# The slot order of a row-maximum pass, shifted by two slots in each step of an attention loop

## The chip, the cores and the metric

The kernel runs on one core of one Trainium2 chip. The metric is device microseconds of one execution. Where a text below says faster or slower, it compares median times of runs on the same chip.

## What is computed

One transformer layer on 1024 tokens of width 512: layer norm with modulation, an attention block with sign weights, a gated residual, a second modulated norm, and a feed-forward block with a shared part and 16 experts of which each token takes two. The change is in the attention, 32 query heads and 8 key/value heads of size 16:

```python
scores = jnp.einsum('bhqd,bhkd->bhqk', q, k) / np.sqrt(HEAD_DIM)
attn = jax.nn.softmax(scores, axis=-1)
out = jnp.einsum('bhqk,bhkd->bhqd', attn, v)
...
x = x + ga * _L0_attn_ref(h, ...)
```

The softmax needs the maximum of each query's row of scores before the exponential.

## The kernel before, in words

**Two passes over the scores.** The work is cut into eight kv groups of four query heads. For each group the scores are computed twice. The main pass computes them with keys on the partitions, so that the probabilities can go straight into the product with V; there a maximum over keys is not to be had cheaply. So a separate maximum pass, one group ahead, computes the scores with queries on the partitions and reduces each row. Its maxima are split into two parts, transposed, and loaded by DMA into two extra rows of `q_ring`, so that the main pass subtracts them within its matmul.

**Steps of the main pass.** A group has 16 steps (8 tiles of 128 keys, for each of two halves of the queries). On TensorE a step is `score` twice (L1351, four matmuls in all; the two of a pair lie on the two halves, or sides, of the partitions, from 0 and from 64), some slots of the maximum pass, `pv` of the step before (L1364, the product with V, eight matmul instructions on all 128 rows), and again some slots. ACT computes the exponential of each score pair (L704, 128 x 1024). POOL loads keys, queries and maxima for later groups and multiplies the output by the inverse sums (`divide`, L504); SP stores and reloads the outputs and sums; DVE inverts the sums (`reciprocals`, L996).

**Slots of the maximum pass.** `PERIOD` (L33) lists 66 slots of a group: 64 units and two transposes of finished maxima (L1345), one for each half. A unit is a matmul (L1341) of 128 queries of one head against 512 keys into one of three PSUM banks, in turn: slot n uses the bank of slot n - 3 and waits until that has been read. `max_unit` (L232) says what unit u works on: side, head, query tile, key half. Four units in a row are a quad: the same tile on both sides and for both key halves. DVE reduces a unit to a column of `mxh` (L956). When the 32 units of a half have been read, DVE combines and splits the maxima (`split_max`, L967 to L985), and the transpose may run. `LEAD` (L35) is how many slots of a group stand ahead of the group before's first step; for group 0 these slots are dealt out, in seven shares (L1010 on DVE, L1410 on TensorE), between the last projections. Later a step takes four slots, and five in steps 5 and 13 (the fifth is there for the transposes).

**Folding.** For the quads named in `FOLDED` (L39), from group 1 on, one side's two units (first and second key half) are replaced. The first becomes a *difference*: the queries times the difference of the two key halves, which lies ready in `k_ring`. ACT takes its relu into SBUF (`fold`, L682, L689). The second becomes a *sum*: DVE adds that relu to the second half's scores and reduces, in one instruction (L952), since max(a, b) = b + relu(a - b). So ACT does one read and DVE one less. `role` (L237) says which unit is which; the difference's bank is free when the relu is done (`above_ready`), and two relu buffers alternate.

With `LEAD` 46 the difference stands in the first place of a step (ahead of PV) and its sum in the third (the first behind PV). ACT takes the relu between the step's two exponentials. Five of the eight quads fold, which is 10 of a period's 16; a plain quad has four reads by DVE.

Of the kernel before, what the change touches and what calls it, by code (L numbers as in the profile page):

```python
# [8 lines left out]
TT = S // P  # L9
# [24 lines left out]
          + [("transpose", 0)] + [("unit", n) for n in range(HALF_UNITS + 2, 2 * HALF_UNITS)])  # L34
LEAD = 46  # L35
FIRST_UNITS = 7
SHARES = 7
assert len(PERIOD) % MAX_BANKS == 0
FOLDED = (0, 1, 3, 5, 6)  # L39
KEYS = S + HALF  # L40
# [12 lines left out]
def build(nc, x, wqkv, wo, qk_scale, v_scale, o_scale, gate, wgu, wd, sgu, sd, c, wmod, out):  # L53
# [7 lines left out]
    with ctx:  # L61
# [170 lines left out]
        def max_unit(u):  # L232

            pair, side = divmod(u, 2)
            return side, pair // TT, (pair // 2) % (TT // 2), pair % 2

        def role(first, kind, u):  # L237

            if kind != "unit":
                return "transpose"  # L240
            u = u % HALF_UNITS
            if first or u % 2 or u // 4 not in FOLDED:
                return "unit"
            return "sum" if u // 2 % 2 else "difference"

# [20 lines left out]
        def step_slots(s):  # L266

            first = LEAD + 4 * s + (s > 5) + (s > 13)
            return [divmod(n, len(PERIOD)) for n in range(first, first + 4 + (s % 8 == 5))]
# [332 lines left out]
        def _(act):  # L602
# [94 lines left out]
            def group(g, first=False, last=False):  # L697
                for s in range(16):
                    for i in range(2):
                        act.wait_ge(scores, g * 32 + (2 * s + i + 1))  # L700
                        if i == 0 and not (first and s < 2):
# [4 lines left out]
                                             ACT.Exp, scale=DH ** -0.5).then_inc(probs_ready, 1)  # L706
                        if i == 0:
                            for ahead, n in step_slots(s):
                                if last and ahead or role(first and not ahead, *PERIOD[n]) != "difference":
                                    continue  # L710
                                fold(g + ahead, n)
                    if s == 0 and not first:
                        read_o(g - 1, 1)
                    if s == 8:
                        read_o(g, 0)

            group(0, first=True)
# [490 lines left out]
        def _(pe):  # L1208
# [170 lines left out]
            def group(g, par, first=False, last=False):  # L1379
# [15 lines left out]
                for s in range(16):  # L1395
                    score(g, par, s, 0, first)
                    score(g, par, s, 1, first)
                    slots(2)
                    if s > 0:
                        pv(g, par, s - 1, first)  # L1400
                    elif not first:
                        pv(g - 1, 1 - par, 15)
                    slots(2)
                    if s % 8 == 5:
                        slots(1)
                slots(len(PERIOD) - done)
# [235 lines left out]
```

## Time and profile before

| what | value |
|---|---|
| runs (us) | 741.23, 744.98, 746.98; median 744.98 |
| profiled execution | 745.29 us, of which the span of the instructions is 743.6 us |
| mean granted clock of TensorE | 0.95 |
| busy, share of the span | PE 90%, PEld 42%, DVE 63%, ACT 52%, POOL 25% |
| chain that ended last, by engine | PE 62%, DVE 14%, DMA 10%, issue 6%, POOL 3%, ACT 2% |

How to read it: the attention loop lies between about 113 and 475 us of the span. PE's busy share is an upper reading, since matmuls are pipelined and their ends are modelled: a matmul that waits for nothing overlaps the one before. DVE and ACT instructions that follow each other closely overlap too, by about a tenth of a microsecond, so start to start is what counts. In the timeline a row merges neighbouring instructions of one kind; its start is that of the first.

### The profile page before, as it was taken

Reading aid. Unit: us, or ns where it says so; the run is one execution under the profiler, and the core shown is the slowest. Engines: PE = TensorE matmul, PEld = TensorE weight load, DVE = VectorE, ACT = ScalarE, POOL = GpSimd, SP = SyncE. Lnnn points to the kernel's source line nnn. Section 1 sums busy time; section 2 is a strip of 40 time slices with the busy share of each in tenths; the row PEclk is TensorE's granted clock in tenths of the full one; section 3 lists DMA queues with packets and bytes.
Section 4 is the critical chain, followed back from the end, with each engine's and each line's share of the span. In section 5 each row is a group of like instructions: output and inputs, shape, how many; then the busy total and the mean of one; then the engine's idle time right before and its main releaser. Section 6 shows DMA issues by size and latency. Waiting matters only on the chain.

```text
span 743.6 us, 10730 instructions
## 1 busy us (share of the span) xinstructions
PE 672.9 (90%) x3189; PEld 311.9 (42%) x3189; DVE 469.3 (63%) x1012; ACT 390.4 (52%) x527; POOL 183.5 (25%) x245
## 2 busy tenths in 40 slices
PE   3998988999999999999996899995999999999991
PEld 2443443333333333333332332332664467767540
DVE  6664897888878888888883683079242245545253
ACT  2751115888888888888885588603410023333220
POOL 2023444132132422222241011045107000000073
PEclk9999897999999999999998799997779999999996
DMA  8676125316142450413358100151205235555273
GB/s 325 288 195 148 47 71 190 124 40 223 50 79 80 101 197 18 107 45 82 80 150 238 35 24 30 38 233 57 113 1 195 87 99 149 163 170 148 94 223 115
DMA packets 44865, 90.23 MB, mean 121 GB/s; under 512 B 16864, under 2 KB 17504, under 8 KB 43168
## 3 DMA queue, kind: packets, MB, share of 16 engines
q1 hardware_dynamic: 22144, 43.36, 18.2%
q0 software_dynamic: 18224, 38.31, 18.1%
q10 hardware_dynamic: 4464, 8.13, 3.1%
q8 instruction: 19, 0.31, 0.2%
q14 instruction: 14, 0.11, 0.1%
HBM read 56.86 MB, written 32.64 MB: 120 GB/s over the span
## 4 chain that ended last, share of the span: by engine, by line
PE 62%; DVE 14%; DMA 10%; issue 6%; POOL 3%; ACT 2%; SPq 1%; POOLq 0%; DVEq 0%; ACTq 0%
PE ps L1212 24%; PE ps L1341 13%; PE ps L1374 13%; DVE mxh L956 7%; PE ps L1360 5%; PE ps L1535 4%; DMA o_d<-r 2%; DMA rt<-o_d 2%; DMA sgu_sb<-in_wqkv 2%; POOL wgu_sb L590 2%; PE ps L1509 2%; DMA k_ring<-k_parts_d 1%; DVE r L952 1%; PE ps L1529 1%; DMA r<-inv_d 1%
## 5 line engine op out<-in xcount | busy, mean ns | idle before, releaser
L704 ACT ACTIVATE rx<-ps 128x1024 f32<-128x1024 f32 x256 | 256.4, 1030 | 71.5 <-PE ps L1360 71.4
L956 DVE TENSOR_REDUCE mxh<-ps 128x1 f32<-128x512 f32 x372 | 239.1, 682 | 32.0 <-PE ps L1341 31.8
L1341 PE MATMUL ps<-k_ring,q_ring 48*128 48x512 f32 x512 | 179.6, 487 | 22.2 <-DVE mxh L956 8.9
L1341 PEld LDWEIGHTS ps<-k_ring,q_ring 48*128 48x128 f32 x512 | 75.9, 190 | 174.3 <-DVE mxh L956 130.0
L1374 PE MATMUL ps<-rx,r 128*32 128x512 f32 x1024 | 140.7, 622 | 0.7 <-ACT rx L704 0.6
L1360 PE MATMUL ps<-q_ring,k_ring 50*128 50x512 f32 x512 | 99.2, 435 | 3.0 <-issue 1.6
L1212 PE MATMUL ps<-r,sgu_sb 128*128 128x512 f32 x208 | 96.5, 624 | 2.0 <-ACT r L737 2.0
L952 DVE CUSTOM_DVE_ANT_0 r<-ps,r 128x512 f32<-128x512 f32 x70 | 48.4, 691 | 44.9 <-PE ps L1341 44.9
L442 POOL DMA_DIRECT2D q_ring<-rt x32 | 18.6, 586 | 193.9 <-DVE rt L992 193.9
L1360 PEld LDWEIGHTS ps<-q_ring,k_ring 50*128 50x128 f32 x512 | 50.9, 192 | 35.4 <-ACT rx L704 29.8
L1212 PEld LDWEIGHTS ps<-r,sgu_sb 128*128 128x128 f32 x208 | 41.1, 201 | 52.7 <-issue 50.3
L1212 PE MATMUL ps<-wgu_sb,r 128*128 x248 | 59.1, 381 | 1.5 <-issue 1.5
L1155 DVE TENSOR_SCALAR r<-ps,mcol 128x128 f32<-128x128 f32 x124 | 42.3, 404 | 26.3 <-PE ps L1509 26.3
L1212 PE MATMUL ps<-r 128*128 128x512 f32 x128 | 56.4, 595 | 2.2 <-DVE r L1047 2.0
L1212 PEld LDWEIGHTS ps<-wgu_sb,r 128*128 128x128 f32 x248 | 44.8, 190 | 7.6 <-issue 2.8
L590 POOL DMA_INDIRECT wgu_sb<-moe_d,pos x16 | 15.2, 951 | 132.5 <-DMA moe_d<-r 127.9
L513 POOL TENSOR_TENSOR r<-r 64x512 f32<-64x512 f32 x16 | 20.4, 1277 | 107.9 <-DMA r<-inv_d 104.0
L689 ACT ACTIVATE r<-ps 128x512 f32<-128x512 f32 x70 | 41.5, 592 | 5.4 <-PE ps L1341 5.4
L1212 PEld LDWEIGHTS ps<-r 128*128 128x128 f32 x128 | 23.9, 190 | 34.0 <-issue 29.4
L1374 PEld LDWEIGHTS ps<-rx,r 128*32 128x32 f32 x1024 | 20.4, 109 | 33.9 <-issue 31.9
L1535 PE MATMUL ps<-r 128*128 x62 | 31.7, 592 | 0.0
L744 ACT ACTIVATE tmp<-ps 128x512 f32<-128x512 f32 x8 | 4.8, 597 | 47.3 <-PE ps L1212 47.2
(186 smaller groups left out, 571.0 us busy)
## 6 DMA issues: line engine op xcount, KB each, us to landing
r<-rows_d SPq DMA_DIRECT2D x31, 256.0 KB, 3.3
moe_d<-r ACTq DMA_DIRECT2D x31, 256.0 KB, 3.4
rows_d<-c_bc POOLq DMA_DIRECT2D x3, 2560.0 KB, 12.9
wgu_sb<-in_wmod SPq DMA_DIRECT2D x1, 4096.0 KB, 25.9
q_parts_d<-wgu_sb SPq DMA_DIRECT2D x16, 256.0 KB, 3.3
q_ring<-q_parts_d POOLq DMA_DIRECT2D x32, 128.0 KB, 3.7
o_d<-r SPq DMA_DIRECT2D x16, 256.0 KB, 2.4
r<-in_wd SPq DMA_DIRECT2D x1, 4096.0 KB, 12.8
```

The source lines that it names most:

```text
L513: nc.gpsimd.tensor_tensor(o, o, inv[rows64, bass.ds(m, 1), half * HALF:(half + 1) * HALF] .rearrange("p a n -> p (a n)"), ALU.mult).then_i ...
L590: nc.gpsimd.indirect_dma_start(out=y_in[:, t, k, :], out_offset=None, in_=moe_d, in_offset=bass.IndirectOffsetOnAxis(ap=pos[:, k, t:t + 1] ...
L689: nc.scalar.activation(above[:, k % 2, :], ps[:, 5 + n % MAX_BANKS, :], ACT.Relu)\
L704: nc.scalar.activation(probs[:, (2 * s + i) % 4, :], ps[:, 2 * i:2 * i + 2, :].rearrange("p b n -> p (b n)"), ACT.Exp, scale=DH ** -0.5).t ...
L952: V.tensor_tensor_reduce(out=r, in0=bank, in1=r, scale=1.0, scalar=LOWEST, op0=ALU.add, op1=ALU.max, accum_out=mxh[:, half, slot:slot + 1])\
L956: V.reduce_max(mxh[:, half, slot:slot + 1], bank, AX).then_inc(max_read, 1)
L1155: last = V.tensor_scalar(xT[:, b, chunk], ps[:, 4 + b, chunk], mcol[:, 3, k:k + 1], mcol[:, 2, k:k + 1], ALU.mult, ALU.add)
L1212: return T.matmul(o, lhsT, rhs, start=(k == 0), stop=(k == n - 1))
L1341: T.matmul(bank, q_ring[r, par, half, h, t * P:(t + 1) * P], k_ring[r, par, keys:keys + HALF], start=True, stop=True).then_inc(max_slot, 1)
L1360: last = T.matmul(ps[:, 2 * i + side, :], k_ring[r, par, kt * P:(kt + 1) * P], q_ring[r, par, half, i, :], start=True, stop=True)
L1374: last = T.matmul(ps[32 * hd:32 * hd + 32, 4, :], vg[:, par, kt, :], probs[:, (2 * s + hd % 2) % 4, (hd // 2) * HALF:(hd // 2 + 1) * HALF] ...
L1535: T.matmul(ps[:, 6 + b, :], actT[:, b, :], wd_sb[:, bass.ds(e, 1), :].rearrange("p a n -> p (a n)"), start=True, stop=True).then_inc(dn_mm, 1)
```

## The change

Three things change together. The units of a quad come in the order first key half of side 0 and of side 1, then second key half of side 1 and of side 0; so difference and sum are the first and the last of a quad instead of the first and third, and the sum lies in the same bank as its difference. `LEAD` grows by two, which puts the difference into the third place of a step and the sum into the second place of the next step. ACT takes the relu behind both exponentials of the step (and behind the copy of the output, in steps 0 and 8) instead of between them. Six of eight quads fold instead of five, 12 of a period's 16. The fifth slot of steps 5 and 13 moves from the step's end to ahead of its first place, which is where the transposes now fall.

```diff
-LEAD = 46
+LEAD = 48
...
-FOLDED = (0, 1, 3, 5, 6)
+FOLDED = (0, 1, 2, 4, 5, 6)
...
         def max_unit(u):
 
-            pair, side = divmod(u, 2)
-            return side, pair // TT, (pair // 2) % (TT // 2), pair % 2
+            quad, r = divmod(u, 4)
+            return (0, 1, 1, 0)[r], quad // (TT // 2), quad % (TT // 2), r // 2
...
-            if first or u % 2 or u // 4 not in FOLDED:
+            if first or u // 4 not in FOLDED:
                 return "unit"
-            return "sum" if u // 2 % 2 else "difference"
+            return ("difference", "unit", "unit", "sum")[u % 4]
...
                                              ACT.Exp, scale=DH ** -0.5).then_inc(probs_ready, 1)
-                        if i == 0:
-                            for ahead, n in step_slots(s):
-                                if last and ahead or role(first and not ahead, *PERIOD[n]) != "difference":
-                                    continue
-                                fold(g + ahead, n)
                     if s == 0 and not first:
                         read_o(g - 1, 1)
                     if s == 8:
                         read_o(g, 0)
+                    for ahead, n in step_slots(s):
+                        if not (last and ahead) and role(first and not ahead, *PERIOD[n]) == "difference":
+                            fold(g + ahead, n)
...
                     score(g, par, s, 1, first)
+                    if s % 8 == 5:
+                        slots(1)
                     slots(2)
...
                     slots(2)
-                    if s % 8 == 5:
-                        slots(1)
```

The changed kernel is two lines shorter behind the fold, so its lines read two less there (L1339 for L1341, L1358 for L1360, L1372 for L1374, L1343 for L1345).

On TensorE, a folded step of group 0 that works on units of group 1, from one score to the next. L1360 are scores, L1341 units, L1374 PV; `above_ready` is ACT's relu, `max_read` a read by DVE. Before:

```order
L1360 MATMUL ps<-q_ring,k_ring 128x512
L1341 MATMUL ps<-k_ring,q_ring 128x512 [waits max_read] x2
L1374 MATMUL ps<-rx,r 32x512 [waits probs_ready]
L1374 MATMUL ps<-rx,r 32x512 x3
L1341 MATMUL ps<-k_ring,q_ring 128x512 [waits max_read]
L1341 MATMUL ps<-k_ring,q_ring 128x512 [waits above_ready]
L1360 MATMUL ps<-q_ring,k_ring 128x512 [waits probs_ready]
```

Now:

```order
L1358 MATMUL ps<-q_ring,k_ring 128x512
L1339 MATMUL ps<-k_ring,q_ring 128x512 [waits max_read]
L1339 MATMUL ps<-k_ring,q_ring 128x512 [waits above_ready]
L1372 MATMUL ps<-rx,r 32x512 [waits probs_ready]
L1372 MATMUL ps<-rx,r 32x512 x3
L1339 MATMUL ps<-k_ring,q_ring 128x512 [waits max_read] x2
L1358 MATMUL ps<-q_ring,k_ring 128x512 [waits probs_ready]
```

The unit that waits for the relu moved from the fourth place, behind PV, to the second, directly ahead of PV.

On ACT, the end of group 0 and the first step of group 1 with the copy of the output (L680). L704 is the exponential, L689 the relu. Before:

```order
L704 ACTIVATE rx<-ps 128x1024 [waits pv_done,scores]
L689 ACTIVATE r<-ps 128x512 [waits max_read,max_slot]
L704 ACTIVATE rx<-ps 128x1024 [waits scores]
L680 ACTIVATE r<-ps 128x512 [waits pv_done]
L704 ACTIVATE rx<-ps 128x1024 [waits pv_done,scores]
L704 ACTIVATE rx<-ps 128x1024 [waits scores]
```

Now:

```order
L704 ACTIVATE rx<-ps 128x1024 [waits pv_done,scores]
L704 ACTIVATE rx<-ps 128x1024 [waits scores]
L680 ACTIVATE r<-ps 128x512 [waits pv_done]
L689 ACTIVATE r<-ps 128x512 [waits max_read,max_slot]
L704 ACTIVATE rx<-ps 128x1024 [waits pv_done,scores]
L704 ACTIVATE rx<-ps 128x1024 [waits scores]
```

The relu moved behind the second exponential and behind the copy.

On TensorE, the first units of group 1 (the one that waits for `k_in1`) and the first transpose (L1345, now L1343). Before:

```order
L1341 MATMUL ps<-k_ring,q_ring 128x512 [waits k_in1,q_in10,max_read]
L1341 MATMUL ps<-k_ring,q_ring 128x512 [waits max_read]
L1374 MATMUL ps<-rx,r 32x512 [waits probs_ready]
L1374 MATMUL ps<-rx,r 32x512 x3
L1345 MATMUL ps<-ident,rt 32x128 [waits max_cols,max_read]
L1341 MATMUL ps<-k_ring,q_ring 128x512 [waits above_ready]
L1341 MATMUL ps<-k_ring,q_ring 128x512 [waits max_read]
```

Now:

```order
L1339 MATMUL ps<-k_ring,q_ring 128x512 [waits k_in1,q_in10,max_read]
L1339 MATMUL ps<-k_ring,q_ring 128x512 [waits max_read]
L1358 MATMUL ps<-q_ring,k_ring 128x512 [waits probs_ready]
L1358 MATMUL ps<-q_ring,k_ring 128x512
L1358 MATMUL ps<-q_ring,k_ring 128x512 [waits probs_ready]
L1358 MATMUL ps<-q_ring,k_ring 128x512
L1343 MATMUL ps<-ident,rt 32x128 [waits max_cols,max_read]
L1339 MATMUL ps<-k_ring,q_ring 128x512 [waits above_ready]
L1339 MATMUL ps<-k_ring,q_ring 128x512 [waits max_read]
L1372 MATMUL ps<-rx,r 32x512 [waits probs_ready]
```

A group's first units moved ahead of a step's scores, and the transpose from behind PV to between scores and units.

## Rows read from the trace of the kernel before

**Rows 1.** Page, costliest groups: form and count | busy us, mean ns | idle before, releaser.

```profile
L956 DVE TENSOR_REDUCE mxh<-ps 128x1 f32<-128x512 f32 x372 | 239.1, 682 | 32.0 <-PE ps L1341 31.8
...
L689 ACT ACTIVATE r<-ps 128x512 f32<-128x512 f32 x70 | 41.5, 592 | 5.4 <-PE ps L1341 5.4
```

**Rows 2.** Chain of waits, 299 to 333 us, PV only: start us, us, what.

```profile
304.94 0.99 PE ps L1374 x8
...
310.66 1.00 PE ps L1374 x8
...
313.38 0.99 PE ps L1374 x8
```

**Rows 3.** Timeline, unfolded step: start us, us, engine, line, operation, count, idle before.

```profile
313.31 1.06 PE L1374 MATMUL ps<-rx,r 128*32 128x512 f32 x8
...
314.30 0.50 PE L1341 MATMUL ps<-k_ring,q_ring 48*128 48x512 f32 x2
...
314.64 0.63 PE L1360 MATMUL ps<-q_ring,k_ring 50*128 50x512 f32 x4
314.84 1.97 DVE L956 TENSOR_REDUCE mxh<-ps 128x1 f32<-128x512 f32 x3 [0.22 <-PE ps L1341]
...
315.11 0.98 PE L1341 MATMUL ps<-k_ring,q_ring 48*128 48x512 f32 x2
...
315.58 0.18 PEld L1341 LDWEIGHTS ps<-k_ring,q_ring 48*128 48x128 f32 x1 [0.52 <-DVE mxh L956]
316.01 0.16 PEld L1374 LDWEIGHTS ps<-rx,r 128*32 128x32 f32 x8 [0.25 <-issue]
```

**Rows 4.** Timeline, folded step just before.

```profile
312.12 0.69 DVE L952 CUSTOM_DVE_ANT_0 r<-ps,r 128x512 f32<-128x512 f32 x1 [0.71 <-PE ps L1341]
...
312.87 0.18 PEld L1341 LDWEIGHTS ps<-k_ring,q_ring 48*128 48x128 f32 x1 [0.28 <-DVE mxh L952]
```

**Rows 5.** Timeline of TensorE and ACT at 219 us, where ACT waited.

```profile
219.19 0.46 PE L1341 MATMUL ps<-k_ring,q_ring 48*128 48x512 f32 x1 [1.19 <-DMA k_ring<-k_parts_d]
...
219.76 0.60 ACT L689 ACTIVATE r<-ps 128x512 f32<-128x512 f32 x1 [0.85 <-PE ps L1341]
```

**Rows 6.** Timeline of ACT, a folded step with the copy.

```profile
316.08 0.59 ACT L689 ACTIVATE r<-ps 128x512 f32<-128x512 f32 x1
316.55 1.03 ACT L704 ACTIVATE rx<-ps 128x1024 f32<-128x1024 f32 x1
317.46 0.62 ACT L680 ACTIVATE r<-ps 128x512 f32<-128x512 f32 x1
317.93 1.98 ACT L704 ACTIVATE rx<-ps 128x1024 f32<-128x1024 f32 x2
```

**Rows 7.** Timeline of DVE in a share ahead of group 0.

```profile
77.50 2.47 DVE L956 TENSOR_REDUCE mxh<-ps 128x1 f32<-128x512 f32 x4
```

**Rows 8.** Timelines of DVE and TensorE around one transpose.

```profile
196.18 0.68 DVE L956 TENSOR_REDUCE mxh<-ps 128x1 f32<-128x512 f32 x1
196.89 0.18 DVE L977 TENSOR_TENSOR rt<-mxh 128x16 f32<-128x16 f32 x1
...
197.40 0.68 DVE L956 TENSOR_REDUCE mxh<-ps 128x1 f32<-128x512 f32 x1
...
199.80 0.24 DVE L998 RECIPROCAL rt<-rt 128x16 f32<-128x16 f32 x1
...
196.75 1.06 PE L1374 MATMUL ps<-rx,r 128*32 128x512 f32 x8
197.63 0.38 PE L1345 MATMUL ps<-ident,rt 128*32 128x128 f32 x2
197.94 0.70 PE L1341 MATMUL ps<-k_ring,q_ring 48*128 48x512 f32 x2
```

**Rows 9.** Timeline of TensorE, last transpose, group 7.

```profile
454.70 0.38 PE L1345 MATMUL ps<-ident,rt 128*32 128x128 f32 x2 [0.64 <-DVE rt L984]
```

**Rows 10.** Waits of TensorE (us, times, longest); chain at the long stall.

```profile
PE ps L1341 <- DMA k_ring<-k_parts_d: 5.7, 2, 4.6
...
398.80 11.96 DMA rt<-o_d
```

## The prediction

> **What bounds the kernel now.** I read the page's costliest groups first, then the chain of waits inside one kv group, then the timeline of single steps. The groups put 372 DVE row maxima of 0.68 us ahead of every other DVE group and show 70 ACT relus of 0.59 us [rows 1]. That invites the reading "DVE bound, so fold more". The chain contradicts it. From one probability-times-V product (PV) to the next a plain step takes 2.72 us (310.66 to 313.38), and the two steps from 304.94 to 310.66, one of which holds a transpose of the maxima, take 5.72, so the transpose step takes 3.01 [rows 2]. Steps with three DVE reads (folded) and with four (not folded) last equally long; a throughput bound of DVE would separate them.
>
> The timeline shows why. In an unfolded step, a unit starts in the third place of the step (the first behind PV) at 314.30. DVE begins to read it at 314.84. The weight load of the unit that reuses this bank (three slots on, the second place of the next step) goes at 315.58, the weight load of PV at 316.01, and PV to the next third place is 313.31 to 314.30 [rows 3]. That is 0.54 + 0.69 for the read + 0.05 + 0.43 + 1.00 = 2.71: a loop through one bank, not anybody's work. In a folded step the third place holds the sum; its DVE read starts at 312.12 and the weight load it releases goes at 312.87, 0.75 against 0.74 [rows 4]. So both kinds of step have the same loop, and all engines idle a little in it: by the same rows TensorE alone would need 0.34 for the unit pair, 0.47 for the scores, 0.43 from the last unit pair to PV and 1.00, 2.24 [rows 3].
>
> **The change part by part.**
>
> *Folded steps.* With the new order and LEAD 48 the third place holds the difference, and the second place of the next step holds the sum, which takes the difference's bank. The loop then runs over ACT's relu instead of DVE's read. One of the two differences of before that ACT stood waiting for started at 219.19, ran 0.46, and the relu began at 219.76, that is 0.11 behind its end [rows 5]; DVE needs 0.04. With 0.50 for the unit as in the normal step: 0.61 + 0.59 for the relu [rows 1] + 0.05 + 0.43 + 1.00 = 2.68 against 2.71. Six of eight quads fold, in two halves and seven periods: 84 steps x -0.03 = **-2.5**. Bounds: a reaction of 0.04 as DVE has gives 2.61 and -8.4; one of 0.20 gives 2.77 and +5. I stay at the row that shows the case. The other 28 steps, and those of group 0, keep a plain unit in the third place and so 2.71; for them nothing changes.
>
> *The relu behind both exponentials.* ACT starts an Exp 0.47 after a relu (316.08 to 316.55), whatever follows an Exp 0.91 after it (316.55 to 317.46), and an Exp 0.47 after the copy of the output (317.46 to 317.93) [rows 6]. So ACT needs 0.47 + 2 x 0.91 = 2.29 of a folded step's 2.68 and stands idle 0.39 ahead of the relu; moving the relu behind the second Exp costs nothing by itself. What is queued ahead of it now: at steps 0 and 8 the copy L680 stands between the second Exp and the relu, and both of these steps fold. The copy's 0.47 exceeds the idle time by 0.08, and behind the relu wait the sum, PV and the next difference. 14 such steps x 0.08 = **+1.1**. Bounds: 0, and the copy's whole 0.62, +8.7.
>
> *The transposes* move from behind PV to ahead of the first place. What they wait for moves too. Taking the start of the previous PV as zero: the second-place unit ahead of it was released by the read of its quad's first unit, which so ended at -0.48; three more reads 0.60 apart end at 1.32 (four take 2.47 [rows 7], one 0.68, so (2.47 - 0.68) / 3). The split of the maxima starts 0.03 after the read (196.18 + 0.68 to 196.89), the transpose 0.74 later (197.63), the unit behind it 0.31 later (197.94) [rows 8]: 2.40. But the sum behind it lands in the bank of a plain unit that DVE reads only behind the split: 196.89 to 197.40 + 0.68 is 1.19, so 1.35 + 1.19 + 0.05 = 2.59, and PV at 3.02 in place of 2.68: +0.34, where before paid 3.01 - 2.71 = 0.30. 14 x 0.04 = **+0.6**; bounds -1 and +3. From PV's weight load 0.43 behind the unit ahead of it [rows 3], against 0.24 between two score pairs (0.47 for two), one sees that the switch between units on half the rows and a matmul on all rows costs 0.2; the transpose, on all rows, now stands between scores and units, where before it stood directly behind PV. The Trainium skill (TensorEngine Tiling (Array Packing), Tiling Modes) says that a change of the tiling mode drains the engine, and the row agrees. By that rule 0.2 more would be paid in each of the 14 transposes, +2.8, and the sum would be 748.2; the working above pays nothing, since DVE releases the transpose only at 2.09, later than any drain ends.
>
> *Two more units ahead of group 0.* The shares of the period between the last projections grow from 46 to 48 slots; there DVE reads them back to back, 0.60 apart [rows 7], so 2 x 0.60 = **+1.2**; bounds 0 (hidden where DVE waits for a projection) and 1.4. At the end the last two units and the transpose of group 7 come half a step earlier; its wait of 0.64 for the split [rows 9] shrinks by about half: **-0.3**, bounds 0 and -0.64.
>
> *Loads.* The first unit of a group needs k_ring; it moves from the first place of step 5 to the third of step 4, 0.81 earlier (314.30 to 315.11) [rows 3]. Before, two units waited 5.7 us in all for k_ring, 4.6 the longest [rows 10]. POOL issues that load behind a division that needs DVE's reciprocal. This reciprocal stands 2.17 behind the transpose (197.63 to 199.80), and the transpose moves from 0.88 behind PV (196.75) [rows 8] to 0.93 ahead of the next: the load comes 1.8 earlier, 1.0 more than needed. Against that, the second long stall is ended by sums that land at a fixed time (398.80 + 11.96) [rows 10], and TensorE now stands one pair of scores and a unit pair, about 1.0, less far when DVE blocks there. I take **0**; bounds -2.5 and +3.
>
> *Sum.* -2.5 + 1.1 + 0.6 + 1.2 - 0.3 + 0 = +0.1. The profiled execution took 745.3 (span 743.6 and 1.7 around it), 0.3 above the median of 745.0 of the three runs, which spread from 741.2 to 747.0. **745.4.**
>
> **The rivals.**
>
> *A, slower: ACT as the new bound at the copy.* If the instructions of ACT add end to end and not start to start, a folded step holds 2 x 1.03 + 0.59 = 2.65 of 2.68, no idle time is left, and the copy's 0.62 goes whole into each of the 14 steps at which it meets a relu. +8.7 in place of +1.1: 753.0. It decides from the point where less than 0.2 of idle time is left ahead of the relu. For it: the relu is now last in ACT's step and the first thing TensorE waits for. Against: the starts in [rows 6] overlap.
>
> *B, faster: DVE's relief counts.* If it is DVE's reading rate that holds the steps, the 14 quads that fold in addition save a read each, 14 x 0.60 = 8.4, and the head and the end stay as above: 745.3 - 8.4 + 1.2 - 0.3 = 737.8. For it: the DVE group leads the page, and every wait at the second place ends with DVE. Against: three reads and four take the same 2.71.
>
> *C, the k_ring load.* If the division does not come earlier, because POOL waits there for something else, each of the six groups whose keys are loaded during the attention can lose up to 0.8: 745.4 + 4.8 = 750.2. For it: the wait exists in two groups already. Against: the order on POOL.
>
> *D, the drain* weighed above: 748.2.
>
> **How the numbers follow.** Forecast 0.58, A 0.16, B 0.13, C 0.08, D 0.05. Faster or slower by over 1% means below 737.9 or above 752.8, about what a measurement of this kernel can tell from no change. B and A lie just at these bounds: of B I count two thirds beyond, of A two thirds, and 0.03 more for a forecast whose worse ends (a slow reaction of ACT, the long stall) add up: faster 0.09, slower 0.14, same 0.77. The range 740 to 752 leaves out B and most of A; downward it holds half of the gain of a quicker reaction of ACT (2.64 per folded step), upward C and D.
>
> **What would show it.** PV to PV in the folded steps should read 2.68, in the unfolded 2.71, in the transpose steps 3.0; the relu should start 0.11 after its difference with ACT idle before it, and 0.08 later behind the copy L680. The page should count 84 relus, 84 sums and 344 plain maxima (each of the 14 new folds takes two away from 372). The first scores of group 0 should start 1.2 later. The forecast is wrong if folded steps fall to 2.5 or below (then bank reuse was not the bound), or if the step after a copy is longer by 0.5 (A), or if k_ring shows up as a releaser in five groups or more (C).

## The result, and the profile after

The changed kernel took 741.08 us (median of 20 runs, 735.12 to 747.11), the kernel before 745.30 (20 runs, 740.75 to 750.63). The ratio is 0.994, with an interval of 0.9913 to 0.9966: 0.6% faster. A second measurement gave 742.69 us and 0.993 (0.989 to 0.997). The time lies in the range, but the forecast of no gain (745.4) was wrong.

The profiled execution of the changed kernel was one of its two longest runs (746.82 us, span 744.7). So the two spans are not to be subtracted; what can be read are single steps, which repeat to 0.01 us. First the page's groups (columns as in [rows 1]):

```profile
L954 DVE TENSOR_REDUCE mxh<-ps 128x1 f32<-128x512 f32 x344 | 223.5, 687 | 79.6 <-PE ps L1339 77.6
...
L689 ACT ACTIVATE r<-ps 128x512 f32<-128x512 f32 x84 | 50.1, 597 | 36.2 <-PE ps L1339 35.9
...
L950 DVE CUSTOM_DVE_ANT_0 r<-ps,r 128x512 f32<-128x512 f32 x84 | 57.2, 681 | 0.0
```

The counts are those expected: 344 plain reads where [rows 1] has 372, 84 relus where it has 70. ACT's idle time ahead of a relu was 5.4 us before and is 36.2 now: ACT waits for the difference, and TensorE for ACT. The chain of waits of the changed kernel, cut to one folded step (start us, us, what), shows who stands in the loop now:

```profile
267.65 0.47 PE ps L1339 x2
268.13 0.02 ACTq L688
268.15 0.04 issue
268.19 0.61 ACT r L689
268.80 0.04 issue
268.85 0.50 PE ps L1339
269.35 0.99 PE ps L1372 x8
```

The difference, ACT's relu, the unit that reuses the bank, PV. (ACTq is ACT's sequencer; experiment 1 comes back to its L688.) In the kernel before, a DVE read stood in the relu's place [rows 3, 4]. The timeline of the next folded step gives the sizes (columns as in [rows 3]):

```profile
270.27 0.55 PE L1339 MATMUL ps<-k_ring,q_ring 48*128 48x512 f32 x2
...
270.88 0.60 ACT L689 ACTIVATE r<-ps 128x512 f32<-128x512 f32 x1 [0.26 <-DVE mxh L950]
...
271.53 0.18 PEld L1339 LDWEIGHTS ps<-k_ring,q_ring 48*128 48x128 f32 x1 [0.41 <-ACT r L689]
271.96 0.16 PEld L1372 LDWEIGHTS ps<-rx,r 128*32 128x32 f32 x8 [0.25 <-issue]
...
272.96 0.18 PEld L1339 LDWEIGHTS ps<-k_ring,q_ring 48*128 48x128 f32 x2 [0.84 <-DVE mxh L950]
```

From third place to third place that is 0.61 + 0.65 + 0.43 + 1.00 = 2.69; the forecast was 2.68. (The releaser named at this relu is DVE's read of the sum just before. It ended by chance at the same time, and it frees the other of the two relu buffers; the sum that frees this one ended 3.2 us earlier. By the groups above most of the relus' waits, 35.9 of 36.2 us, end with the difference.) A transpose step of the same group, for its sizes:

```profile
263.55 1.06 PE L1372 MATMUL ps<-rx,r 128*32 128x512 f32 x8
...
264.90 0.17 DVE L975 TENSOR_TENSOR rt<-mxh 128x16 f32<-128x16 f32 x1
...
265.41 0.69 DVE L954 TENSOR_REDUCE mxh<-ps 128x1 f32<-128x512 f32 x1
265.55 0.14 PEld L1343 LDWEIGHTS ps<-ident,rt 128*32 128x32 f32 x2 [0.47 <-DVE rt L982]
...
266.58 0.16 PEld L1372 LDWEIGHTS ps<-rx,r 128*32 128x32 f32 x8 [0.25 <-issue]
```

The step lengths, from the starts of PV, side by side:

| kind of step | before | after, groups 1 to 6 | after, groups 0 and 7 | forecast |
|---|---|---|---|---|
| folded | 2.71 | 2.68 to 2.69 | 2.60 to 2.61 | 2.68 |
| folded, with the copy L680 | 2.71 | 2.70 | 2.70 | 2.76 |
| plain | 2.71 | 2.70 | 2.70 | 2.71 |
| with the transpose | 3.02 | 3.02 | 3.02 | 3.02 |
| group without a stall | 43.96 | 43.73 | | |

The surprise is the third column: the same folded steps are 0.08 shorter in groups 0 and 7. These groups are written out in ACT's program, while groups 1 to 6 run in its loop, where the thresholds of the waits are worked out in registers.

### The profile page after: what moved, and what is told of

Same layout as the page of the kernel before. It is cut to its first block, busy times and chain, and to the rows that moved or that the text cites. A ratio compares the mean times of both kernels' runs of the same rounds, so it can differ in the third digit from the quotient of the medians.

```text
span 744.7 us, 10786 instructions
## 1 busy us (share of the span) xinstructions
PE 675.2 (91%) x3189; PEld 319.1 (43%) x3189; DVE 462.5 (62%) x1014; ACT 398.8 (54%) x541; POOL 183.0 (25%) x245
## 4 chain that ended last, share of the span: by engine, by line
PE 62%; DMA 11%; DVE 10%; ACT 6%; issue 5%; POOL 4%; SPq 1%; POOLq 0%; ACTq 0%; DVEq 0%
PE ps L1210 22%; PE ps L1339 15%; PE ps L1372 14%; DVE mxh L954 5%; ACT r L689 4%; PE ps L1533 4%; PE ps L1358 2%; DMA rt<-o_d 2%; POOL wgu_sb L590 2%; DMA sgu_sb<-in_wqkv 2%; PE ps L1507 2%; DMA o_d<-r 2%; DMA q_ring<-q_parts_d 1%; DMA k_ring<-k_parts_d 1%; PE ps L1527 1%
## 5 line engine op out<-in xcount | busy, mean ns | idle before, releaser
L954 DVE TENSOR_REDUCE mxh<-ps 128x1 f32<-128x512 f32 x344 | 223.5, 687 | 79.6 <-PE ps L1339 77.6
L704 ACT ACTIVATE rx<-ps 128x1024 f32<-128x1024 f32 x256 | 247.6, 1026 | 27.0 <-PE ps L1358 27.0
L1339 PE MATMUL ps<-k_ring,q_ring 48*128 48x512 f32 x512 | 182.5, 492 | 21.8 <-DVE mxh L954 9.1
L1339 PEld LDWEIGHTS ps<-k_ring,q_ring 48*128 48x128 f32 x512 | 74.6, 190 | 184.8 <-DVE mxh L954 76.4
L1372 PE MATMUL ps<-rx,r 128*32 128x512 f32 x1024 | 140.7, 622 | 0.7 <-ACT rx L704 0.6
L1358 PE MATMUL ps<-q_ring,k_ring 50*128 50x512 f32 x512 | 88.7, 416 | 2.8 <-issue 1.6
L689 ACT ACTIVATE r<-ps 128x512 f32<-128x512 f32 x84 | 50.1, 597 | 36.2 <-PE ps L1339 35.9
L1358 PEld LDWEIGHTS ps<-q_ring,k_ring 50*128 50x128 f32 x512 | 51.1, 194 | 24.5 <-ACT rx L704 12.0
L950 DVE CUSTOM_DVE_ANT_0 r<-ps,r 128x512 f32<-128x512 f32 x84 | 57.2, 681 | 0.0
L1372 PEld LDWEIGHTS ps<-rx,r 128*32 128x32 f32 x1024 | 20.6, 109 | 33.5 <-issue 31.3
```

The source lines that it names most:

```text
L689: nc.scalar.activation(above[:, k % 2, :], ps[:, 5 + n % MAX_BANKS, :], ACT.Relu)\
L704: nc.scalar.activation(probs[:, (2 * s + i) % 4, :], ps[:, 2 * i:2 * i + 2, :].rearrange("p b n -> p (b n)"), ACT.Exp, scale=DH ** -0.5).t ...
L950: V.tensor_tensor_reduce(out=r, in0=bank, in1=r, scale=1.0, scalar=LOWEST, op0=ALU.add, op1=ALU.max, accum_out=mxh[:, half, slot:slot + 1])\
L954: V.reduce_max(mxh[:, half, slot:slot + 1], bank, AX).then_inc(max_read, 1)
L1339: T.matmul(bank, q_ring[r, par, half, h, t * P:(t + 1) * P], k_ring[r, par, keys:keys + HALF], start=True, stop=True).then_inc(max_slot, 1)
L1358: last = T.matmul(ps[:, 2 * i + side, :], k_ring[r, par, kt * P:(kt + 1) * P], q_ring[r, par, half, i, :], start=True, stop=True)
```

## The experiments

**1. ACT's loop written out.** Theory: the reaction of 0.11 us [rows 5] comes of the thresholds in registers.

```diff
-            with act.Fori(0, NKV - 2) as i:
-                group(i + 1)
+            for g in range(1, NKV - 1):
+                group(g)
```

> The changed kernel with ACT's six middle groups written out instead of looped; same work, same order. Theory (ACT's reaction): in the loop the thresholds of its waits are register values that are worked out between the waits, which costs the relu about 0.07 us behind its difference; outside the loop folded steps already take 2.61. Expected: folded steps of groups 1 to 6 fall from 2.68-2.69 to 2.61, plain steps stay at 2.70; 60-odd folded steps x 0.075 = 4.5 to 5 us off the attention loop (353.1 from first to last PV in the changed kernel, so about 348.5), ratio to before about 0.988. Rival (groups 0 and 7 are quicker for another reason, TensorE's own loop or less DMA traffic): folded steps stay at 2.68, ratio 0.994.

Measured: 737.51 us, ratio to before 0.9876 (0.9841 to 0.9911). The folded steps are 2.60 to 2.62; plain and transpose steps stay at 2.70 and 3.02, and so do the steps with the copy (2.70), which had been counted among those that gain. A repeat:

> The changed kernel with ACT's loop over groups 1 to 6 written out, a second time. Theory (folded steps 2.60 in place of 2.685, 60 of them in groups 1 to 6 that hold no transpose, 5 us less): 4 to 6 us below the changed kernel of the same call and 6 to 9 below the kernel before. Rival (the first run of it was lucky in stalls and head, and the steps give back elsewhere): within 2 us of the changed kernel.

739.00 us, ratio 0.9903 (0.9869 to 0.9937). That is 3.7 us below the changed kernel measured beside it (742.69), where 4 to 6 were expected, and the runs of the two overlap (735.4 to 743.5 and 737.2 to 750.2), so that the times alone do not settle it. The steps do: a group without a stall takes 43.09 in place of 43.73, which is 3.8 us in six groups. The timeline of a folded step of the repeat:

```profile
265.80 0.72 PE L1339 MATMUL ps<-k_ring,q_ring 48*128 48x512 f32 x2
...
266.33 0.60 ACT L689 ACTIVATE r<-ps 128x512 f32<-128x512 f32 x1 [0.17 <-PE ps L1339]
...
266.98 0.18 PEld L1339 LDWEIGHTS ps<-k_ring,q_ring 48*128 48x128 f32 x1 [0.17 <-ACT r L689]
267.40 0.16 PEld L1372 LDWEIGHTS ps<-rx,r 128*32 128x32 f32 x8 [0.24 <-issue]
...
268.40 0.19 PEld L1339 LDWEIGHTS ps<-k_ring,q_ring 48*128 48x128 f32 x2 [0.84 <-DVE mxh L954]
```

0.53 + 0.65 + 0.42 + 1.00 = 2.60. Only the first term differs, 0.53 in place of 0.61. So it is the reaction of ACT that became shorter. (The chain of waits of this kernel names TensorE alone in the folded steps, by the modelled ends of its matmuls; in the rows above the weight load still goes 0.05 behind the end of the relu.)

The trace of the changed kernel shows where the 0.08 goes. `fold` has two waits ahead of the relu: for the difference, then (L688) for the SBUF buffer. In the loop a register instruction of ACT's sequencer, for the threshold of the second wait, carries the first one: it is the ACTq L688 of the chain above, and it starts 0.08 ahead of each of the 55 relus that start 0.61 behind their difference. In groups 0 and 7, and in the loop written out, no such instruction stands there; the relu carries the wait itself and starts at 0.53. So the delay is this register instruction between the wait and the relu, rather than a comparison with a register as such. No run moved it ahead of the wait.

**2. The same on the kernel before.** Edit: the diff of experiment 1 in the old order.

> The kernel before with ACT's loop over groups 1 to 6 written out, so that its waits compare with constants. Theory (the reaction of ACT counts only where a relu stands in the loop through one bank, which is so in the new order alone): steps stay at 2.71 folded or not, transpose steps 3.02, time within 1 us of the kernel before. Rival (register thresholds cost ACT 0.075 us at every Exp and relu and the steps of both kernels hang on that): steps fall to 2.63 to 2.65 and the time by 5 us or more. The first scores of group 0 should come 47.9 to 48.1 us after the first maximum unit, as in the two profiles of the old order so far, and no stretch at the low clock should stand between 65 and 72 us, if the later head of the changed kernel comes of its own two units; otherwise the low clock there is chance.

Measured: 745.71 us, ratio 0.9986 (0.9955 to 1.0017); steps 2.70 to 2.72. ACT's reaction counts only where the relu stands in the loop, in the new order. (Its head, 49.83 us against the 47.9 to 48.1 expected, is taken up in experiment 8.)

**3. No folding.**

```diff
-FOLDED = (0, 1, 2, 4, 5, 6)
+FOLDED = ()
```

> The changed kernel with no quad folded: all 64 units of a group are read by DVE, ACT takes no relu; order, LEAD, transposes and reciprocals as in the changed kernel. Theory (a loop through one bank bounds a step, whoever reads it): all steps 2.70, that is 0.02 for each folded step inside ACT's loop and 0.09 for each of about 12 outside, 2.5 us in all, and the transposes up to 0.1 more; attention loop 355.5 to 357.5 against 353.1, ratio to before 0.997 to 0.999, although DVE reads 84 units more (512 instead of 344 and 84 sums). Rival (DVE's reading is the bound and folding its relief): 84 more reads of 0.60 us, 50 us, ratio 1.05 or more.

This reads all 512 units plainly, with no relu and no sum. Measured: 754.81 us, ratio 1.0096 (1.0059 to 1.0133). Ordinary steps stay at 2.70 although DVE has four reads in each, so DVE's rate is not the bound. But the transpose steps, expected to change by 0.1 at most, went from 3.02 to 3.62. The timeline of such a step, from PV to PV:

```profile
270.89 1.06 PE L1372 MATMUL ps<-rx,r 128*32 128x512 f32 x8
...
272.24 0.17 DVE L975 TENSOR_TENSOR rt<-mxh 128x16 f32<-128x16 f32 x1
...
272.75 1.28 DVE L954 TENSOR_REDUCE mxh<-ps 128x1 f32<-128x512 f32 x2
...
274.08 0.18 PEld L1339 LDWEIGHTS ps<-k_ring,q_ring 48*128 48x128 f32 x1 [0.41 <-DVE mxh L954]
...
274.51 0.16 PEld L1372 LDWEIGHTS ps<-rx,r 128*32 128x32 f32 x8 [0.24 <-issue]
```

Behind the split DVE has two units to read (1.28) before the bank of the second-place unit is free; with quad 0 folded it has one (0.68). 14 x 0.60 = 8.4 us, and the kernel is 7.4 us above before. Folding pays there, not in the ordinary steps.

**4. Folding quad 0 alone.** Edit: `FOLDED = (0,)`.

> The changed kernel folding quad 0 alone (that of the transpose steps), the other seven quads of a half as plain units. It computes the same maxima with 70 sums and relus fewer. Theory (of 84 folds, the 14 at the transposes save 0.6 us each since DVE reads one bank less behind the split, the other 70 save 0.01 to 0.02 each inside ACT's loop and 0.09 in groups 0 and 7): transpose steps 3.02, all others 2.70, time 2 to 3 us above the changed kernel, so 743 to 746, near the kernel before. Rival (DVE's reading rate holds the steps): 70 more reads of 0.60 us, time up by 20 us or more and nearly the kernel without any fold plus nothing, 750 and above.

Measured: 749.06 us, ratio 1.0015 (0.9981 to 1.0049); the time is 3 us above what was expected at most, for a reason that stays open, and only 0.9 below the rival's 750. The steps decide, and they are as expected: transpose 3.02, all others 2.70 to 2.71. DVE reads 484 units plainly and 14 as sums, 70 instructions more than the 344 and 84 of the changed kernel, and the group lasts 43.91 against 43.73. The rival of a DVE bound (20 us and more) is out.

**5. All eight quads folded, ACT's loop written out.**

```diff
-FOLDED = (0, 1, 2, 4, 5, 6)
+FOLDED = (0, 1, 2, 3, 4, 5, 6, 7)
```

> The changed kernel with ACT's loop written out and all eight quads of a half folded in place of six (quads 3 and 7 in addition): 112 sums and relus in place of 84. Theory (a folded step loops over ACT's relu and takes 2.60 us when ACT reacts in 0.04, a plain one loops over DVE's read and takes 2.70): the four plain steps of a group fall to 2.60, transpose steps stay at 3.02 or rise a little where the split follows a sum of 0.69 in place of a read of 0.68, and the time falls by 28 x 0.1 = 2.8 us against the run with six folds and ACT's loop written out, 735 to 738. Rival (ACT, with two exponentials and a relu in every step and the copy in two, becomes the bound): steps of 2.6 with the excess of the copy, about 0.2 us each, and a time no lower than with six folds, 738 to 741.

Measured: 737.21 us, ratio 0.9836 (0.9775 to 0.9897, six runs). Ordinary steps 2.60; the transpose steps fell to 2.74, unforeseen. With quad 7, the last of a half, folded, DVE has fewer reads to do ahead of the split, and this starts 0.96 behind PV where it stood at 1.35 (263.55 to 264.90 above):

```profile
259.99 1.06 PE L1372 MATMUL ps<-rx,r 128*32 128x512 f32 x8
...
260.95 0.17 DVE L975 TENSOR_TENSOR rt<-mxh 128x16 f32<-128x16 f32 x1
...
262.72 0.16 PEld L1372 LDWEIGHTS ps<-rx,r 128*32 128x32 f32 x8 [0.24 <-issue]
```

And the steps with the copy are 2.81, 0.21 more than 2.60: here ACT is the bound, as in rival A, though with a third of its 0.62. ACT's rows around the copy, first of this kernel, then of the changed one:

```profile
270.16 1.93 ACT L704 ACTIVATE rx<-ps 128x1024 f32<-128x1024 f32 x2
271.96 0.62 ACT L680 ACTIVATE r<-ps 128x512 f32<-128x512 f32 x1
272.44 0.63 ACT L689 ACTIVATE r<-ps 128x512 f32<-128x512 f32 x1
272.92 1.07 ACT L704 ACTIVATE rx<-ps 128x1024 f32<-128x1024 f32 x1
```

```profile
271.38 1.94 ACT L704 ACTIVATE rx<-ps 128x1024 f32<-128x1024 f32 x2
273.81 1.94 ACT L704 ACTIVATE rx<-ps 128x1024 f32<-128x1024 f32 x2 [0.50 <-PE ps L1358]
275.80 0.60 ACT L680 ACTIVATE r<-ps 128x512 f32<-128x512 f32 x1
276.29 0.59 ACT L689 ACTIVATE r<-ps 128x512 f32<-128x512 f32 x1
276.77 1.03 ACT L704 ACTIVATE rx<-ps 128x1024 f32<-128x1024 f32 x1
```

In the changed kernel the step ahead of the copy is a plain one: ACT has no relu there and 0.50 us to spare, and runs ahead by enough to take the copy. With that step folded too there is nothing to spare. A repeat:

> The changed kernel with ACT's loop written out and all eight quads folded, a second time, beside the version with the old order in group 0. Theory: regular group of 42.37 us, 11 us less in seven groups than before, less 1 to 3 us of head: 8 to 11 us below the kernel before, ratio 0.985 to 0.989. Rival (the first measurement of six runs was lucky): ratio 0.990 or above, as with six folds.

737.68 us, ratio 0.989 (0.9846 to 0.9934). The regular group is 42.38 us against 43.10 with six folds, but this profile has longer stalls on loads in group 2 (steps of 5.19, 4.07 and 3.91). From the times alone eight folds (737.21, 737.68) and six (737.51, 739.00) can't be told apart. Both beat the kernel before; against the changed kernel (0.994 and 0.993) the medians are lower, but some of the intervals touch or overlap.

**6. Eight folds in the old order.** Edit: experiments 2 and 5 together, on the kernel before.

> The kernel before, in its own order, with ACT's loop written out and all eight quads folded in place of five. Theory (in the old order the third place of a step holds a sum or a plain unit and the loop through its bank runs over DVE's read, folded or not; only the new order puts the relu there): the ordinary steps stay at 2.70 to 2.72 and the time falls by no more than the transpose steps give, 14 x 0.3 = 4.2 us, so 742 to 747. Rival (it is the number of folds that counts and not the order): ordinary steps of 2.60 to 2.65 and a time of 735 to 740, as the new order with eight folds has.

Measured: 747.61 us, ratio 1.0022 (0.9992 to 1.0053); ordinary steps 2.70 to 2.72, transpose steps 3.02. The timeline says why:

```profile
258.90 0.50 PE L1341 MATMUL ps<-k_ring,q_ring 48*128 48x512 f32 x2
...
259.43 0.69 DVE L952 CUSTOM_DVE_ANT_0 r<-ps,r 128x512 f32<-128x512 f32 x1 [0.73 <-PE ps L1341]
...
260.18 0.18 PEld L1341 LDWEIGHTS ps<-k_ring,q_ring 48*128 48x128 f32 x1 [0.43 <-DVE mxh L952]
```

The bank of the third place is read by DVE, folded or not, as in [rows 4]. 42 folds more give nothing in the old order; in the new order with ACT's loop written out the same eight folds go with 2.60. It is the new order, with the slots shifted and the relu moved, that makes a fold shorten a step.

**7. The loads.** Two kernels move DVE's reciprocals, on which POOL's load of `k_ring` hangs: three slots later in the changed kernel (7 and 40 for 4 and 37), and three earlier in the kernel before (1 and 34).

> The changed kernel with DVE's two reciprocals of a period three slots later (behind slots 7 and 40 instead of 4 and 37), about 1.8 us later, which is where they stood against the steps before the change. Theory (loads): the k_ring load and the sums then come 1.8 later again, while the first unit still is needed 0.8 earlier: the stall of group 2 (3.50 us for its step in the changed kernel, 3.68 before) grows by 1 to 1.8, the long stall of group 6 by 0.5 to 2, other groups may show a wait of up to 0.8 each at their first unit; attention loop 355 to 360 against 353.1, ratio to before 0.998 to 1.005. Rival (the stalls owe nothing to the reciprocals): attention loop 353, ratio 0.994.

744.41 us, ratio 0.9972 (0.994 to 1.0004). The stalls do not follow as expected: new ones in groups 1 and 4 (steps of 3.48 and 3.27), group 2 no longer than it was (3.31 against 3.50), and the long one in group 6 shorter (the group takes 54.36 against 56.62 and 55.05).

> The kernel before with the two reciprocals of a period three slots earlier (behind slots 1 and 34), nothing else. Theory (loads): the stall of group 2 (step of 3.68) loses about 0.97 and falls to 2.71, the long stall of group 6 loses 0.5 to 2; all other steps stay at 2.71 and 3.01; attention loop 355 to 356.5 against 358.0, ratio 0.996 to 0.998. Rival: stalls and time unchanged, ratio 1.000.

746.25 us, ratio 0.9978 (0.9946 to 1.001). The stall of group 2 went (2.71), others came (3.46 in group 1, 4.38 in group 3), and the transpose steps rose from 3.02 to 3.07, unforeseen. And the earlier reciprocals in the changed kernel with ACT's loop written out:

> The changed kernel with ACT's loop over groups 1 to 6 written out (as in the run that measured 737.51 us against 747.42) and DVE's reciprocals placed at slots 1 and 34 in place of 4 and 37. Theory (the steps are set by the loop through one bank, with a reaction of ACT of 0.04 us; the stalls on loads change from run to run and do not follow the place of the reciprocal): folded steps 2.60 to 2.61, plain 2.70, transpose steps 3.02, time 736 to 739, like the run without the earlier reciprocals within 1.5 us. Rival (an earlier reciprocal brings POOL's loads earlier and takes the stalls of groups 2 and 6 away): these stalls lose 2 us or more, time 734 to 735.5.

741.66 us, ratio 0.9916 (0.9882 to 0.9951); steps as expected, time 2.7 us above the top of what was expected. The stall of group 2 went here as well, which fits a stall that hangs on the reciprocal. It is not shown by that: the kernels of experiments 4 and 6 have no such stall either, with the reciprocals in their place. One came in group 3 (3.35), and group 6 takes 54.50 us where two profiles without this edit have 56.69 and 54.20. What the edit moves in the small stalls is less than the long one scatters from run to run, and no gain is left in the time.

**8. The head.** From the first maximum unit to the first scores the kernel before needs 47.95 us, the changed one 50.33. A part of the difference is a stretch at the lower of the two clocks (1.2 GHz, granted clock 0.5) in the first 10 us behind the first unit. (Another such stretch, which begins 10 to 15 us behind the first unit, stands in all 18 profiles.) The profile's windows (stretch, length, busy times of PE, PEld, DVE, ACT and POOL, granted clock, DMA share, GB/s) of the kernel before, of experiment 2, and of the second profile of the changed kernel:

```profile
65.00:70.00 5.00, 3.85 (x11) 1.80 (x12) 4.16 (x7) 0.00 (x0) 0.00 (x0) 1.00 0.22 71
```

```profile
65.00:70.00 5.00, 4.15 (x9) 1.84 (x10) 4.45 (x8) 0.00 (x0) 0.00 (x0) 0.77 0.15 48
```

```profile
70.00:75.00 5.00, 5.00 (x9) 2.08 (x8) 3.71 (x7) 1.88 (x4) 0.59 (x1) 0.67 0.01 2
```

That second profile belongs to this run:

> The changed kernel as it is, a second time, beside the others on the same chip. Theory (steps -2.9 us, head +0.7 at a like clock, stalls and the part behind the loop unchanged on the mean): 1.5 to 4.5 us below the kernel before, ratio 0.994 to 0.998. Rival (there is a gain beyond the steps, for instance fewer stalls on loads): 4.5 us or more below, ratio under 0.994, and the stalls of group 6 shorter than 12 us in the profile.

742.69 us, ratio 0.993. Three edits look for the reason. The first deals the two new units to the last share (6, 7, 6, 7, 6, 7 and 9 slots), with ACT's loop written out:

> The changed kernel with ACT's loop written out and the two additional units dealt to the last share of the head alone (shares of 6, 7, 6, 7, 6, 7 and 9 slots in place of 6, 7, 7, 7, 7, 7, 7). Theory (the two units cost two reads of DVE, 0.60 each, wherever they stand, and the rest of the 2.3 to 4 us that the head grew is clock and chance): first scores 49 to 51 us after the first unit, loop and steps as in the run with ACT's loop written out (folded 2.60), time 736 to 739. Rival (in the shares ahead of a projection they delay TensorE's projections and so the split behind them): head shorter by 1 to 2 us, 48 to 49.5, time 735 to 736.5.

741.37 us, 2.4 above what was expected at most, ratio 0.9919 (0.9887 to 0.9951), first scores 51.05 us behind the first unit: no shorter than the 51.20 and 51.22 of experiment 1. The second keeps the old order of units in group 0 of the changed kernel, the third brings the new order to group 0 of the kernel before:

> The changed kernel with the units of group 0 (which folds nothing) in the old order, left and right half of the rows by turns; groups 1 to 7 in the new order. Theory (the low clock behind the first unit comes of the new order, whose units stand in pairs on the same half of the rows): no low clock there, the sixth unit 5.9 us behind the first in place of 7.8, first scores 48.3 to 49.3 us behind the first unit, time 1 to 2 us below the changed kernel, 739 to 741.5. Rival (chance, or where the kernel's start lies): low clock as in all profiles of the new order, sixth unit at 7.8, first scores at 50.3 to 51.2, time as the changed kernel, 741 to 744.

> The kernel before with the units of group 0 alone in the new order; LEAD, folds and groups 1 to 7 as before. Theory (the new order brings the low clock): sixth unit 7.8 us behind the first, first scores at 49.8 to 50.5, time 1 to 2 us above the kernel before. Rival: sixth unit at 5.9 in most profiles, first scores at 47.9 to 48.3, time as the kernel before within 1 us.

743.30 us, ratio 0.9953 (0.9915 to 0.9992), head 51.30, low clock there, sixth unit at 7.6 us; and 745.46 us, ratio 1.0015 (0.9979 to 1.0051), head 49.17, low clock there too. The first of these theories, that the new order brings the low clock, falls with the first of the two: the old order shows it as well. The fastest version with the old order in group 0 says the same:

> The changed kernel with ACT's loop written out, all eight quads folded, and group 0 in the old order of units. Theory: steps as with eight folds (2.60, transpose steps 2.74, copy steps 2.81), head 1 to 2 us shorter than there, time 734 to 736.5, the fastest of all. Rival: head at 51 us as there, time 736 to 738.

737.34 us, ratio 0.9897 (0.9853 to 0.9941), head 51.25. All 13 profiles with `LEAD` 48 show the early stretch, and two of five with 46, though up to it the same instructions run but for the order of units. What triggers it stays open, and so does whether `LEAD` has a part in it. With that stretch the head of the kernel before is 49.2 to 49.8, without it 47.9 to 48.2.

## Why the prediction was wrong

**What was right.** The bound: a loop through one bank, not DVE's rate (experiments 3, 4 and 6). The folded step in ACT's loop, 2.68 forecast, 2.68 to 2.69 measured. The transpose step, 3.02 forecast, 3.01 to 3.03 measured, term by term: split 1.35 behind PV, one read behind it, PV at 3.03 in the rows above. Rival D asked for 0.2 more in each transpose step. No such addition shows: the transpose waits 0.47 for DVE's split (L982) and starts 2.00 behind PV. The rule that D took from the Trainium skill (TensorEngine Tiling (Array Packing), Tiling Modes), that a change of the tiling mode drains the engine, is neither borne out nor refuted by that.

**Which steps failed.** The loop was read rightly; what failed are sizes in the sum. The loop's own terms came to -2.9 in place of -1.1, the loads to -2.6 in place of 0, the head to +2.0 in place of +1.2. Term by term, from steps that repeat from group to group:

| term | forecast | measured |
|---|---|---|
| folded steps, copy and transposes, in groups 1 to 6 | part of -0.8 | 6 x (43.73 - 43.96) = -1.4 |
| the same in groups 0 and 7 | part of -0.8 | eight steps x -0.10 = -0.8 |
| end of group 7 | -0.3 | (31.86 - 32.74) + 0.2 = -0.7 |
| head | +1.2 | +2.0 |
| loads | 0 | about -2.6, with a scatter of 2 |

1. "84 steps x -0.03" took one reaction of ACT for all groups. [Rows 5] is an instance from ACT's loop, with the register instruction between wait and relu. Where none stands there the reaction is 0.08 shorter, the lower bound that the prediction itself gave (2.61). Eight steps of groups 0 and 7 had it at once.
2. "14 such steps x 0.08 = +1.1" for the copy was mis-sized: the copy steps are 2.70, so 14 x 0.015 = +0.2 against a folded step. The idle time was counted in one step alone; the plain step ahead of it lets ACT run ahead. The copy then waits for PV's end alone, and the relu behind it starts 0.63 behind its difference, where it starts at 0.61 without a copy. The sum of ACT's starts itself was about right: at steps of 2.60 it leaves 2.60 - 2.29 = 0.31 of idle time for the copy's 0.47, 0.16 too little, and experiment 5, where that cover is gone, shows 0.21.
3. The end: "its wait of 0.64 for the split [rows 9] shrinks by about half" held, as the row below shows; but the three steps around it together went from 6.87 to 6.22, and the other 0.4 of the -0.7 was not foreseen. The last transpose of the changed kernel, in its timeline:

```profile
453.28 0.27 PE L1343 MATMUL ps<-ident,rt 128*32 128x128 f32 x1 [0.35 <-DVE rt L982]
```

4. The head: two reads of 0.60 were forecast. The mean over the changed kernel, its repeat, the late reciprocals and the old order in group 0 is 50.6 us; over the five profiles of the old kernel and its variants with `LEAD` 46 it is 48.6. Against those of the five that have the low clock, 49.5 on the mean, the units cost about 1.1; the rest of +2.0 is the clock, as far as two profiles can tell.
5. The loads: "I take 0". From first to last PV the same five profiles of the old order take 354.6 to 358.5 us, mean 356.8; the four of the new take 350.1 to 353.1, mean 351.3. Of the 5.5 us between them the first three rows of the table explain 2.9 (the forecast had 1.1). The other 2.6 lie in the stalls, 2.2 of them in group 6. The reason given there for taking nothing, sums that land at a fixed time, is what failed. The reciprocal that ends that wait starts anywhere from 401.0 to 422.4 us in the 18 profiles, and moves with TensorE's arrival at group 6 (correlation 0.94).

What it ends is a round trip of outputs and sums: SP stores the outputs, then reloads outputs and sums. The chain shows the store (before; then the changed kernel with the reload, which took 11.96 before [rows 10]):

```profile
384.06 14.10 DMA o_d<-r
```

```profile
385.73 10.88 DMA o_d<-r
...
397.24 12.59 DMA rt<-o_d
```

The timeline shows how far the store is issued behind POOL's first load of `k_ring` there, 0.64 us before and 1.99 in the changed kernel:

```profile
383.42 0.56 POOL L434 DMA_DIRECT2D k_ring<-k_parts_d  x1
...
384.06 0.34 SPq L298 DMA_DIRECT2D o_d<-r  x1
```

```profile
383.74 0.56 POOL L434 DMA_DIRECT2D k_ring<-k_parts_d  x1
...
385.73 0.34 SPq L298 DMA_DIRECT2D o_d<-r  x1
```

The trip, from the issue of the store to the reciprocal, sorts by that distance in all 18 profiles. At 0.2 to 0.8 us it takes 26.1 to 27.3 (the old order, and the changed kernel with late reciprocals); at 1.3 to 2.0 it takes 23.7 to 25.2 (the new order, eleven profiles); at 2.5 and 3.2 it takes 21.5 (the two kernels of experiment 7 with early reciprocals). So the edits of experiment 7 move it both ways. The load that comes earlier, 1.7 us against PV where the prediction had 1.8, also shortens the trip that the prediction took as given: 26.7 us on the mean of four profiles of the old order, 24.1 of three of the changed kernel (one with the old order in group 0), all with the reciprocals in their place. That this 2.7 is the 2.6 of the stalls is not shown. With late reciprocals the trip is long and group 6 yet no longer (54.36 us), since TensorE waits there 7.6 us for `k_ring`; and in the versions with ACT's loop written out groups 1 to 6 lose 11.9 to 19.3 us to stalls, against 13.3 to 15.6 in the old order, although their trips are short. Why the trip is longer when the store follows the load closely stays open too; in the kernel of experiment 2 it was not the store but the reload that took long (7.67 and 18.46 us).

Together -5.5 + 2.0 = -3.5, near the measured difference of 4.2 us (interval 2.5 to 6.5). The first three rows make 1.8 of the miss, and the steps show them; the loads make 2.6, which rests on few profiles and is shown in part; the head went 0.8 the other way.

**The rivals.** A (copy on ACT) did not come here. Once the step ahead of the copy folds as well, ACT does decide there, but with 0.21 a step and not with 0.62. B (DVE's relief) is refuted by experiments 3 and 4. C (the load of `k_ring` comes late) holds for one group of six: group 2 stalls in both profiles of the changed kernel (steps of 3.50 and 3.60 where 3.02 is regular) and, in the old order, in one profile of the four that have the reciprocals in their place (3.68, else 2.70 to 2.84 where 2.70 is regular); that is about 0.5 us.

## What to carry to other kernels

When neighbouring steps with more and with less work last equally long, look for the loop through one buffer and ask which engine frees that buffer: moving work between engines pays only where it shortens that loop. Then ask what stands between a wait in that loop and the instruction that it releases: here it was a register instruction for the next wait, 0.08 us a step, and writing out ACT's loop took 3.8 us off six groups, about as much as the change itself gained. Count an engine's idle time over two or three steps, since the step before can lend it. And do not take the end of a wait for a DMA as a fixed time: look at which transfers the change issues earlier or later.

## What the hardware showed beyond expectation

- ACT's start behind TensorE's result: 0.53 us from the start of the unit where the relu carries the wait itself, 0.61 where a register instruction of ACT's sequencer carries it, in otherwise equal steps; eight steps of each group in the loop gain 0.08 each when it is written out.
- The runs' scatter goes with the granted clock: of the 20 runs of the changed kernel the shortest, 735.12 us, had a mean clock of 0.956, the longest, 747.11, 0.939. A line through the 20 falls by 5.7 us for each 0.01 of clock. At a clock of 0.947 such lines give 743.0 us for the changed kernel, 743.1 for its repeat, and 746.6 for 121 runs of the kernel before: 3.5 to 3.6 us at an equal clock.
